# Linear attention with a dense side branch: V's matmuls on other PSUM banks, state and statistics in another order

### What does this kernel compute?

```python
xn = _layernorm(x, axis=-1)                 # x: (32, 2048, 1024) float32
# 16 heads of 64; q, k, v = xn @ W*.T; phi = elu + 1
def step(carry, inp):                       # over the 2048 tokens
    S, z = carry
    pq_t, pk_t, v_t = inp
    S = S + pk_t[..., :, None] * v_t[..., None, :]
    z = z + pk_t
    num = jnp.einsum('bhd,bhde->bhe', pq_t, S)
    den = jnp.sum(pq_t * z, axis=-1, keepdims=True) + EPS
    return ((S, z), num / den)
attn = out @ Wo.T + bo
# ffn: complex dense layer whose two 512 x 512 matrices are unfolded from small tensors
out_real = x_real @ W_real.T - x_imag @ W_imag.T + bias_real
out_imag = x_real @ W_imag.T + x_imag @ W_real.T + bias_imag
return x + attn + concatenate([out_real, out_imag])
```

### What was edited?

V's matmuls (emit_A_v) write bP instead of bN, and V's copies read it there. In each chunk but the first of a group, the first half of the state update, emit_SD(c, 0), goes between the third and the fourth numerator group. The statistics of the next group are split two and two between its third and fourth chunk, where it was three and one, and they and the normalization are emitted behind emit_shadow. Each weight is loaded by one DMA instead of four.

```diff
--- before.py
+++ after.py
@@ -62,7 +62,7 @@
         self.block = block
         self.sem = sems
         self.cnt = {"pe": 0, "dve": 0, "act": 0}
-        self.dmac = {"wg": 0, **{f"w{i}": 0 for i in range(16)},
+        self.dmac = {"wg": 0, "w0": 0, "w1": 0, "w2": 0, "w3": 0,
                      "ld0": 0, "ld1": 0, "ld2": 0, "ld3": 0, "ld4": 0, "ld5": 0, "ld6": 0,
                      "st0": 0, "st1": 0}
         self.stage = {k: [] for k in self.ENG}
@@ -232,7 +232,7 @@
 
         import contextlib as _ctl
         semstack = ctxmgr
-        semnames = ["pe", "dve", "act", "wg"] + [f"w{i}" for i in range(16)] + [
+        semnames = ["pe", "dve", "act", "wg", "w0", "w1", "w2", "w3",
                     "ld0", "ld1", "ld2", "ld3", "ld4", "ld5", "ld6", "st0", "st1"]
         sems = {n: ctxmgr.enter_context(nc.semaphore(f"s_{n}")) for n in semnames}
         with nc.Block() as block:
@@ -285,15 +285,11 @@
 
             def load_weight(k, idx, war_evt=None):
                 K.wait("gp", war_evt)
-                evs = []
-                for q in range(4):
-                    ring = f"w{4 * idx + q}"
-                    K.dma("gp", ring,
-                          lambda e, k=k, idx=idx, q=q: e.dma_start(
-                              wstage[idx % 2][:, 2 * q:2 * q + 2, :],
-                              w_d[k].rearrange("(r p) k -> p r k", p=128)[:, 2 * q:2 * q + 2, :]))
-                    evs.append((ring, K.dmac[ring]))
-                w_evt[k] = evs
+                K.dma("gp", f"w{idx}",
+                      lambda e, k=k, idx=idx: e.dma_start(
+                          wstage[idx % 2][:, :, :],
+                          w_d[k].rearrange("(r p) k -> p r k", p=128)))
+                w_evt[k] = (f"w{idx}", K.dmac[f"w{idx}"])
 
             load_weight("Wq", 0)
             load_weight("Wk", 1)
@@ -335,7 +331,7 @@
 
             def weight_prep(k, idx):
                 stg = wstage[idx % 2]
-                K.wait_all("pe", w_evt[k])
+                K.wait("pe", w_evt[k])
                 last_evac = None
                 for r in range(8):
                     gT.before_write("pe")
@@ -735,28 +731,28 @@
                 p = c % 2
                 cm = c % MC
                 for bk in (0, 1):
-                    gN[bk].before_write("pe")
+                    gP[bk].before_write("pe")
                 g_xnfm.before_read("pe")
                 if c == 0:
                     K.wait("pe", wt_evt["Wv"])
                 for kc in range(8):
                     for bk in (0, 1):
                         K.pe(lambda e, kc=kc, bk=bk, cm=cm: e.matmul(
-                            bN[bk][:, :], xn_fm[:, kc, 128 * cm:128 * (cm + 1)],
+                            bP[bk][:, :], xn_fm[:, kc, 128 * cm:128 * (cm + 1)],
                             wt["Wv"][:, kc, 512 * bk:512 * (bk + 1)],
                             start=(kc == 0), stop=(kc == 7)), sig=(kc == 7 and bk == 1))
                 ev_v = ("pe", K.cnt["pe"])
                 for bk in (0, 1):
-                    gN[bk].wrote(ev_v)
+                    gP[bk].wrote(ev_v)
                 g_xnfm.read(ev_v)
                 g_vsb[p].before_write("act")
                 evs = []
                 for bk in (0, 1):
-                    gN[bk].before_read("act")
+                    gP[bk].before_read("act")
                     ev = K.act(lambda e, bk=bk, p=p: e.copy(
                         v_sb[p][:, :].rearrange("p (h w) -> p h w", w=66)[:, 8 * bk:8 * (bk + 1), 0:64],
-                        bN[bk][:, :].rearrange("p (h w) -> p h w", w=64)))
-                    gN[bk].read(ev)
+                        bP[bk][:, :].rearrange("p (h w) -> p h w", w=64)))
+                    gP[bk].read(ev)
                     evs.append(ev)
                 g_vsb[p].wrote(*evs)
 
@@ -935,24 +931,24 @@
                     emit_mask(c, 3)
                     emit_num_group(b, 2)
                     emit_epi(b, 2)
+                    emit_SD(c, 0)
                     emit_num_group(b, 3)
                     emit_epi(b, 3)
-                    emit_SD(c, 0)
                     emit_SD(c, 1)
-                    mm = c // MC + 1
-                    if mm * MC < NCH_:
-                        if c % MC == 2:
-                            g_stats[mm % 2].before_write("dve")
-                            emit_stats_chunk(mm, 0)
-                            emit_stats_chunk(mm, 1)
-                            emit_stats_chunk(mm, 2)
-                        elif c % MC == 3:
-                            emit_stats_chunk(mm, 3)
-                            emit_rstd(mm)
-                            for cc in range(MC):
-                                emit_normalize(mm, cc)
                     emit_shadow(c)
                     next_num = b + 1
+                mm = c // MC + 1
+                if mm * MC < NCH_:
+                    if c % MC == 2:
+                        g_stats[mm % 2].before_write("dve")
+                        emit_stats_chunk(mm, 0)
+                        emit_stats_chunk(mm, 1)
+                    elif c % MC == 3:
+                        emit_stats_chunk(mm, 2)
+                        emit_stats_chunk(mm, 3)
+                        emit_rstd(mm)
+                        for cc in range(MC):
+                            emit_normalize(mm, cc)
                 if c % (4 * MC) == 4 * MC - 1:
                     K.flush()
             while next_num < NCH_:
```

### Where does the old version spend its time?

The page is one execution under the profiler, slowest core; times in us unless marked ns, Lnnn a source line. Parts: engine busy times, 40 slices in busy tenths (PEclk is TensorE's granted clock), DMA queues, the critical chain, the costliest instruction groups (busy, mean ns, idle before and its releaser), DMA issues.

```text
span 2241.5 us, 33428 instructions; the slowest of 8 cores (2223.9 to 2241.5 us)
## 1 busy us (share of the span) xinstructions
PE 1799.5 (80%) x11792; PEld 918.3 (41%) x11792; DVE 968.0 (43%) x2148; ACT 549.4 (25%) x885; POOL 19.3 (1%) x35
## 2 busy tenths in 40 slices
PE   2455879787887979798887979798887979888787
PEld 1202434444443444444444444444344444444443
DVE  0055434445343454434453454434444444444343
ACT  2432213222221222212221322212221322122120
POOL 2000000000000000000000000000000000000000
PEclk9999878797887979798888979798888978788897
DMA  7301010111101010110101010110101010110000
GB/s 127 55 1 38 20 38 20 38 38 39 38 20 57 1 57 19 39 38 20 57 20 48 10 57 20 39 38 20 57 20 41 17 48 29 39 38 20 29 1 38
DMA packets 23548, 77.82 MB, mean 35 GB/s; under 512 B 2832, under 2 KB 2848, under 8 KB 23392
## 3 DMA queue, kind: packets, MB, share of 16 engines
q1 hardware_dynamic: 9216, 33.56, 4.6%
q10 hardware_dynamic: 9216, 33.56, 4.1%
q0 software_dynamic: 4960, 8.57, 2.6%
HBM read 50.53 MB, written 33.55 MB: 38 GB/s over the span
## 4 chain that ended last, share of the span: by engine, by line
PE 68%; DVE 20%; ACT 6%; issue 4%; DMA 1%; POOL 0%; DVEq 0%; ACTq 0%; SPq 0%; POOLq 0%
PE bP L685 13%; PE bN L744 12%; PE bN L530 10%; PE bP L530 10%; PE bP L690 10%; DVE sc_sb L579 4%; DVE att_tok L640 3%; DVE out L714 3%; ACT pk_tok L776 2%; PE bT L494 2%; PE bT L657 2%; PE bS L565 2%; DVE xn_fm L503 2%; DVE rec_t L639 1%; DVE den_t L635 1%
## 5 line engine op out<-in xcount | busy, mean ns | idle before, releaser
L685 PE MATMUL bP<-wt_Wo,att_fm 128*128 128x512 bf16 x1024 | 296.1, 454 | 17.8 <-DVE att_fm L665 17.8
L744 PE MATMUL bN<-wt_Wv,xn_fm 128*128 128x512 bf16 x1024 | 299.7, 458 | 0.1
L690 PE MATMUL bP<-wstg,xn_fm 128*128 128x512 bf16 x1024 | 231.5, 379 | 0.0
L635 DVE TENSOR_SCALAR den_t<-bN 128x4 f32<-128x4 f32 x256 | 41.2, 161 | 411.9 <-PE bN L612 383.8
L579 DVE TENSOR_TENSOR sc_sb<-bS,mask 128x512 bf16<-128x512 f32 x256 | 176.9, 691 | 60.1 <-PE bS L565 52.8
L685 PEld LDWEIGHTS bP<-wt_Wo,att_fm 128*128 128x128 bf16 x1024 | 114.6, 114 | 184.6 <-issue 109.4
L539 ACT ACTIVATE xn_tok<-bN 128x512 bf16<-128x512 f32 x128 | 76.4, 597 | 464.1 <-PE bN L530 386.1
L744 PEld LDWEIGHTS bN<-wt_Wv,xn_fm 128*128 128x128 bf16 x1024 | 116.2, 116 | 162.9 <-issue 90.5
L714 DVE TENSOR_TENSOR out<-bP,x 128x512 f32<-128x512 f32 x128 | 88.5, 691 | 150.7 <-PE bP L698 145.3
L690 PEld LDWEIGHTS bP<-wstg,xn_fm 128*128 128x128 bf16 x1024 | 100.1, 98 | 120.9
L756 ACT CAST v_sb<-bN 128x512 bf16<-128x512 f32 x128 | 74.9, 585 | 297.1 <-PE bN L744 295.0
(11 more groups left out here) (103 smaller groups left out, 1822.7 us busy)
## 6 DMA issues: line engine op xcount, KB each, us to landing
x<-L_attn_x SPq DMA_DIRECT2D x64, 512.0 KB, 4.5
y<-out ACTq DMA_DIRECT2D x64, 512.0 KB, 4.3
wstg<-L_attn_Wq POOLq DMA_DIRECT2D x4, 512.0 KB, 11.4
wstg<-L_attn_Wk POOLq DMA_DIRECT2D x4, 512.0 KB, 21.3
wstg<-L_attn_Wv POOLq DMA_DIRECT2D x4, 512.0 KB, 11.7
wstg<-L_attn_Wo POOLq DMA_DIRECT2D x4, 512.0 KB, 11.9
ident<-c_ident POOLq DMA_DIRECT2D x1, 32.0 KB, 6.6
mask<-c_mask POOLq DMA_DIRECT2D x1, 32.0 KB, 6.8
```

The lines of the kernel that those rows point to most:

```text
L685: K.pe(lambda e, ic=ic, bk=bk: e.matmul(bP[bk][:, :], att_fm[:, ic, :], wt["Wo"][:, ic, 512 * bk:512 * (bk + 1)], start=(ic == 0), stop=Fa ...
L690: K.pe(lambda e, kc=kc, bk=bk, cmb2=cmb2: e.matmul(bP[bk][:, :], xn_fm[:, kc, 128 * cmb2:128 * (cmb2 + 1)], m_sb[:, kc, 512 * bk:512 * (bk ...
L744: K.pe(lambda e, kc=kc, bk=bk, cm=cm: e.matmul(bN[bk][:, :], xn_fm[:, kc, 128 * cm:128 * (cm + 1)], wt["Wv"][:, kc, 512 * bk:512 * (bk + 1 ...
```

### How fast was the old version?

| what | value |
|---|---|
| time, median of 3 | 2236.02 us (2234.67 to 2236.25) |
| profiled execution, its own time | 2243.0 us |
| its span on the slowest core | 2241.5 us |
| mean granted TensorE clock | 0.860 |
| TensorE busy | 80% |
| VectorE busy | 43% |
| ScalarE busy | 25% |
| idle of TensorE before the numerators (L603) for att_tok | 54.1 us |
| idle of TensorE before the numerators (L603) for v_sb | 11.4 us |
| V's 16 matmuls, at granted clock 1.00 / 0.72 / 0.59 | 3.62 / 4.92 / 5.95 us |

### What did the forecast say?

TensorE, in order and busy 80% of the span, was taken to bound the kernel. Terms of 48 + 35 + 26 - 3 = 106 us, plus 10 us for the clock, gave 2352 us, between 2312 and 2395.

### What happened to the run time?

Slower: a run takes 6.7% more time than it did.

The changed kernel took 2385.11 us (median of 9 runs) against 2236.45 us (median of 10), a ratio of 1.0668 with a 95% interval of 1.0656 to 1.0680: 149 us slower. The profiled execution took 2385.8 us. Executions in which the cores of one half of the chip ran at a lower granted clock are left out of the ratios; one that is left in, of the kernel with V on bP and nothing else changed, had two cores at a granted clock of 0.81 for 108 of their last 147 us, and took 2358.2 us against 2345.6 and 2344.0 us of that kernel's other two.

What follows compares the result with a forecast made beforehand.

Steps and rivals of the forecast that it cites:

- the price of the clock: More idle time may hold the granted clock at its lower level for longer, slowing matmuls such as V's: 10 us added.
- The output projection waits for V's copies: Third and fourth chunk of each group: with shared banks it waits for both copies, about 1.5 us in 32 chunks, 48 us.
- V waits for the last phi_k in the first chunk of a group: V's matmuls wait until the last phi_k has read bP: 2.1 us plus a signal, in 16 groups, 35 us.
- One more chunk of statistics ahead of the first transpose of xn: Fourth chunk: one more chunk of statistics on VectorE delays the first xn transpose, 15 times 1.7 us, 26 us.
- The shadow copies: Now ahead of the normalization, they fit into ScalarE's idle time before it; no cost counted.
- What was to come back, 0 to 5 us: The numerators' 11.4 us wait for V's copies vanishes, but Z matmuls behind still wait for pk_tok: 0 to 5 us gained.
- S's first half: Fills part of the numerators' att_tok wait, but the next att_tok transpose waits for VectorE's last epilogue anyway: nothing gained.

### Why was the prediction right in kind and 33 us short?

The forecast was 2352 us, 116 us more than before, in a range of 2312 to 2395 us; 2385 us was measured, 149 us more. The main cause is that V's matmuls share PSUM banks with the output projection and with the last evacuations of q and k: with that alone changed the kernel took 113 us more, and with all else changed but V's banks left alone it took 27 us more. The mechanisms were right; the term that failed is the price of the clock, put at 10 us. That the sum came out only 33 us short is partly luck: the three losses cost 97, 50 and 27 us one at a time, 174 us where the forecast had 109, and lost 25 us of that by coming together.

- **The output projection waits for V's copies.** Forecast 32 times 1.5 us, 48 us. Measured 50.9 us of waiting; with this wait alone the kernel took 50 us more. Right in mechanism and size, though other stages of that kernel gained and lost time as well.
- **V waits for the last phi_k in the first chunk of a group.** Forecast 16 times 2.1 us and a signal, 35 us. The wait is 35.9 us, as forecast, but its price is not: with this wait alone the kernel took 97 us more. V's matmuls behind it took 5.21 to 5.30 us instead of 3.62 in every group, and those of the second chunk ran partly at 1.2 GHz in every group, where before 9 of 16 groups had them at full clock. When about the same delay was put there as ten unused matmuls (2.32 us) and not as idle time, the kernel took 51 us more. So of the 97 us about 35 are the delay itself, 46 (33 to 58) come with TensorE standing idle, and 16 with any delay at this place. This split holds for the kernel before; in the changed kernel the same exchange of idle time for matmuls brought nothing.
- **One more chunk of statistics ahead of the first transpose of xn.** Forecast 26 us. The wait for xn_pre grew by 23.8 us, and the changed kernel without the move of V's banks took 27 us more. Right. The shadow copies did hide in ScalarE's idle time: TensorE has no wait for s_bf in the kernel after.
- **What was to come back, 0 to 5 us.** The numerators' wait for V's copies (11.4 us) vanished and Z's wait for pk_tok grew by 18.1 us, as forecast. S's first half cut the numerators' wait for att_tok, yet in the fourth chunk the time from the last matmul of an output projection to the next transpose of att_tok stayed the same in nearly all groups, 8.58 us before and 8.59 after (start to start): VectorE's last epilogue decides it. Nothing was gained.
- **The clock.** This is the term that was mis-sized: 10 us forecast, for more time at the lower level. By the granted clock that time grew from 628 to 744 us. If TensorE had been busy all that time, the 116 us more would cost half, 58 us, an estimate from above. The changes of TensorE's waits add up to 100 us; that leaves 49 us of the 149, or 43 us of the 143 between the two profiled spans, which fits. The Trainium skill (TensorE: Matmul & The Clock Gate, section "HAM oscillation — how this bites in real kernels") describes a kernel in which each burst of matmuls starts at the lower clock because of a wait of 3 to 5 us before it. The trace agrees in kind, and with a shorter wait: granted clock 1.00 up to the end of the 2.21 us wait, 0.67 on average in the 5.2 us behind it.
- **What the clock term is not.** It can't be summed wait by wait. The two waits cost 97 and 50 us alone and 113 us together. With the first of them filled with ten unused matmuls, the fully changed kernel was no faster (ratio 1.0667 against 1.0668): V behind it fell from 5.30 to 3.61 us, and the rest of the group took 1.7 us more, 1.09 us of it up to the end of the second chunk's V, to a mean group length of 136.52 us both times. The groups of the kernels of this case mostly have one of four lengths, 126.3 (before), 129.7, 133.1 and 136.5 us (after), with 37.6, 41.0, 44.4 and 47.8 us of them at 1.2 GHz. What a wait costs then depends on whether it moves the groups from one of these lengths to another, and not on its own length alone; this is read from the traces, and no run was made to test it.

Left open: what holds the groups at these four lengths, with and without the filled wait. The rows show the lengths and the time at 1.2 GHz together, but no run sets the clock apart from the waits. The 9 us between 113 + 27 and 149 us are within the intervals of the ratios (104 to 122 and 23 to 31 us). The single weight DMAs and the move of S's first half were not tried alone.

### What carries over to other kernels?

Before two matmul groups share a PSUM pair, look up for every place in the order who emptied it last and when: an evacuation that was hidden while TensorE wrote other banks becomes a wait when the next matmuls want the same ones. Price a wait of TensorE by its length only where the stretch behind it keeps its clock level, as here the output projection did (50 us for 50 us of waits); ahead of V's matmuls at full clock a wait cost here almost three times its length (97 us for 36 us). And read the length of a loop's period group by group before adding up such prices: if it keeps to a few values, as here, several small costs can share one step, and taking one of them away can bring nothing.

### What did the runs show of the hardware?

A TensorE wait of 2.2 us between 28 us of dense matmuls and 16 matmuls more was followed by the lower level in all 16 groups on the slowest core of the changed kernel: the clock fell about when these matmuls began, and its mean over them was 0.67 in the group shown. The wait alone does not decide it: in the kernel with only V's banks moved, V's matmuls behind the same wait took 5.05 to 5.25 us in 12 groups of core 0 and 3.61 us in the other 4.

The groups of the changed kernel, but for the first, last 136.47 to 136.58 us, with V on bP in the first chunk alone 133.03 to 133.24 us, while those of the kernel before lie between 126.3 and 131.7 us: the same instructions in each, but V's matmuls of the second chunk, for one, took 3.6 us in nine groups and 5.0 to 5.3 in seven.

The Trainium skill (TensorE: Matmul & The Clock Gate, section "Part 1: The HAM clock gate (the "warmup" mystery)") puts the penalty of the slow first matmuls of a kernel at under 1% of a typical kernel's span. That is one start; here the lower level came back in every group. V's matmuls and the first half of the output projection alone, 128 stretches of 3.62 us at full clock, took 299.7 and 296.1 us before, 132 us over 463 us, or 6% of the span.
